# The diagonal product of a Mamba-2 layer in fp32 instead of three bf16 products

**Trace summary.** The page is one execution under the profiler, slowest core; times in us unless marked ns, Lnnn a source line. Parts: engine busy times, 40 slices in busy tenths (PEclk is TensorE's granted clock), DMA queues, the critical chain, the costliest instruction groups (busy, mean ns, idle before and its releaser), DMA issues.

```text
span 1934.0 us, 33050 instructions
## 1 busy us (share of the span) xinstructions
PE 1774.6 (92%) x10664; PEld 1362.3 (70%) x10792; DVE 1450.4 (75%) x1945; ACT 1512.6 (78%) x2278; POOL 1133.9 (59%) x840
## 2 busy tenths in 40 slices
PE   5799999999999999998677999999999999999876
PEld 3577777777777777766556777777777777777654
DVE  5668778787878777776667787877878777877765
ACT  3888888888888888887248888888888888888841
POOL 3366666566656666555334666666656676666551
PEclk9999999999999999999789999999999999999987
DMA  4112111212112211111221211222121121211110
GB/s 137 60 51 73 67 67 44 77 61 77 62 49 72 72 66 47 69 50 45 88 82 54 73 67 50 72 67 71 40 77 67 72 67 44 93 50 66 45 54 23
DMA packets 48827, 124.15 MB, mean 64 GB/s; under 512 B 15136, under 2 KB 15648, under 8 KB 40336
## 3 DMA queue, kind: packets, MB, share of 16 engines
q1 hardware_dynamic: 48784, 123.60, 18.7%
HBM read 120.39 MB, written 2.88 MB: 64 GB/s over the span
## 4 chain that ended last, share of the span: by engine, by line
ACT 33%; DVE 28%; issue 22%; PE 10%; DMA 3%; POOL 1%; DVEq 1%; ACTq 1%; SPq 1%; POOLq 0%
DVE conv L1224 14%; ACT L829 5%; ACT L934 4%; ACT mix_hi L944 4%; ACT decay L934 3%; ACT wg_hi L800 3%; DVE mix L1351 3%; DMA load_raw<-w_out 3%; ACT y_sq L1007 2%; ACT xs_hi L940 2%; PE ring L504 2%; ACT yt_hi L1002 2%; PE ring L505 2%; PE ring L506 2%; ACT conv L819 2%
## 5 line engine op out<-in xcount | busy, mean ns | idle before, releaser
L1224 DVE SCALAR_TENSOR_TENSOR conv<-ring,par,conv 128x511 f32<-128x511 f32 (+2 forms) x480 | 356.4, 746 | 55.9 <-ACT conv L819 44.3
L1129 POOL TENSOR_TENSOR y<-y_sum,gate 128x512 f32<-128x512 f32 x128 | 167.6, 1309 | 307.7 <-DVE y_sum L1381 285.5
L1069 POOL TENSOR_TENSOR tile_lo<-tile_raw,tile_hi 128x512 fp32r<-128x512 f32 x162 | 234.9, 1458 | 183.2 <-ACT tile_hi L792 183.2
L1351 DVE SCALAR_TENSOR_TENSOR mix<-decay,gram 128x1024 f32<-128x1024 f32 x128 | 236.1, 1844 | 77.5 <-ACT decay L934 77.1
L504 PE MATMUL ring<-xn_hi,tile_hi 128*128 128x512 f32 x648 | 274.3, 423 | 13.3 <-POOL tile_lo L1069 9.2
L1357 DVE TENSOR_TENSOR mix_lo<-mix,mix_hi 128x1024 bf16<-128x1024 f32 x128 | 197.0, 1539 | 84.9 <-ACT mix_hi L944 84.7
L506 PE MATMUL ring<-xn_hi,tile_lo 128*128 128x512 f32 x648 | 256.0, 395 | 0.0
L505 PE MATMUL ring<-xn_lo,tile_hi 128*128 128x512 f32 x648 | 255.0, 393 | 0.0
L504 PE MATMUL ring<-wg_hi,xn_hi 128*128 128x512 f32 x536 | 220.9, 412 | 4.7 <-POOL wg_lo L1077 3.1
L504 PE MATMUL ring<-wo_hi,yt_hi 128*128 128x512 f32 x512 | 216.3, 422 | 2.8 <-DVE yt_lo L1409 2.8
L825 ACT ACTIVATE x_cm<-conv 128x512 f32<-128x512 f32 x128 | 80.7, 631 | 175.5 <-DVE conv L1224 174.1
(11 more groups left out here) (180 smaller groups left out, 4506.0 us busy)
## 6 DMA issues: line engine op xcount, KB each, us to landing
tile_raw<-w_xbc SPq DMA_DIRECT2D x160, 256.0 KB, 2.6
load_raw<-w_gate SPq DMA_DIRECT2D x32, 1024.0 KB, 4.9
load_raw<-w_out SPq DMA_DIRECT2D x32, 1024.0 KB, 4.9
part<-x_in SPq DMA_DIRECT2D x2, 1024.0 KB, 5.7
rows_rhs<-cum_rows SPq DMA_DIRECT2D x128, 6.0 KB
rows_lhs<-cum_rows SPq DMA_DIRECT2D x128, 6.0 KB
load_raw<-w_base SPq DMA_DIRECT2D x2, 1024.0 KB, 4.9
x_cm<-x_in SPq DMA_DIRECT2D x2, 1024.0 KB, 5.2
```

The source lines that it names most:

```text
L1069: nc.gpsimd.tensor_tensor(tile_lo[:, slot, :], tile_raw[:, slot, :], f(tile_hi[:, slot, :]), ALU.subtract).then_inc(tile_lo_done, 1)
L1129: nc.gpsimd.tensor_tensor(y[:, :], y_sum[:, :], gate[:, s % 2, :], ALU.mult).then_inc(y_done, 1)
L1224: ins = nc.vector.scalar_tensor_tensor(out=total[:, d:SEQ], in0=ring[:, bank, 0:SEQ - d], scalar=par[:, o + 3 - d:o + 4 - d], in1=total[:, ...
L1351: nc.vector.scalar_tensor_tensor(out=mix[:, :, :], in0=decay[:, :, :], scalar=1.0, in1=gram[:, c:c + 1, :].to_broadcast([P, HALF_HEADS, P] ...
```

**Old kernel.**

| | before |
|---|---|
| time, median of 3 runs | 1931.85 us (1930.9 to 1932.79) |
| profiled execution, own time | 1935.81 us |
| its span | 1934.0 us |
| granted TensorE clock, mean | 0.978 |
| PE busy | 1774.6 us (92%) |
| ACT busy | 1512.6 us (78%) |
| DVE busy | 1450.4 us (75%) |
| POOL busy | 1133.9 us (59%) |
| mix_hi copy (ACT, L944) | x128, 135.1 us, 1056 ns each |
| xs_hi copy (ACT, L940) | x128, 79.5 us, 621 ns each |
| mix_lo subtraction (DVE, L1357) | x128, 197.0 us, 1539 ns each |
| xs_lo subtraction (POOL, L1111) | x128, 185.9 us, 1452 ns each |

**Reference program.**

```python
xs  = x * dt[..., None]
L   = jnp.exp(segment_sum(Ac))
Gm  = jnp.einsum('bcihn,bcjhn->bhcij', C, B)
Y_diag = jnp.einsum('bhcij,bcjhd->bcihd', Gm * L, xs)
states = jnp.einsum('bckhn,bhck,bckhd->bchdn', B, decay_states, xs)
...
y = (Y_diag + Y_off).reshape(b, l + pad, NH, HD) + D_res
y = y[:, :l].reshape(b, l, DIN) * jax.nn.silu(gate)
```

**Patch.** The diagonal product takes `mix` and `xs` as they are, in fp32, one matmul for each head. The four operations that made the bf16 halves, their semaphores and their buffers are gone. Two small buffers take over the one other use of the old ones, the mask rows that are written once before the loop.

```diff
-        mix_hi = sb("mix_hi", [P, HALF_HEADS, P], BF16)
-        mix_lo = sb("mix_lo", [P, HALF_HEADS, P], BF16)
+        mask_rhs = sb("mask_rhs", [P, HALF_HEADS, P], BF16)
+        mask_lhs = sb("mask_lhs", [P, P], BF16)
         xs = sb("xs", [P, HALF_CH])
-        xs_hi = sb("xs_hi", [P, HALF_CH], BF16)
-        xs_lo = sb("xs_lo", [P, HALF_CH], BF16)
...
-                        pe.wait_ge(mix_lo_done, done(b, g, s))
-                        pe.wait_ge(xs_lo_done, done(b, g, s))
+                        pe.wait_ge(mix_done, done(b, g, s))
+                        pe.wait_ge(xs_done, done(b, g, s))
                         for j in range(HALF_HEADS):
                             cols = slice(j * HEAD_DIM, (j + 1) * HEAD_DIM)
-                            for m, xx in ((mix_hi, xs_hi), (mix_hi, xs_lo), (mix_lo, xs_hi)):
-                                last = nc.tensor.matmul(ps_y[:, cols], m[:, j, :], xx[:, cols], start=False,
-                                                        stop=(m is mix_lo), skip_group_check=True)
+                            last = nc.tensor.matmul(ps_y[:, cols], mix[:, j, :], xs[:, cols], start=False, stop=True,
+                                                    skip_group_check=True)
                         last.then_inc(ydiag_ready, 1)
...
-                def hi_xs(g, s):
-
-                    act.wait_ge(xs_done, done(b, g, s))
-                    act.wait_ge(ydiag_ready, done(b, g, s, 1))
-                    nc.scalar.activation(xs_hi[:, :], xs[:, :], ACT.Copy).then_inc(xs_hi_done, 1)
-
-                def hi_mix(g, s):
-                    act.wait_ge(mix_done, done(b, g, s))
-                    nc.scalar.activation(mix_hi[:, :, :], mix[:, :, :], ACT.Copy).then_inc(mix_hi_done, 1)
...
-                def lo_xs(g, s):
-                    pool.wait_ge(xs_hi_done, done(b, g, s))
-                    nc.gpsimd.tensor_tensor(xs_lo[:, :], xs[:, :], xs_hi[:, :], ALU.subtract).then_inc(xs_lo_done, 1)
...
-                def lo_mix(g, s):
-                    dve.wait_ge(mix_hi_done, done(b, g, s))
-                    nc.vector.tensor_tensor(mix_lo[:, :, :], mix[:, :, :], mix_hi[:, :, :],
-                                            ALU.subtract).then_inc(mix_lo_done, 1)
```

More of the change, by code:

```diff
@@ L208, in layer_kernel @@
         diff_done, decay_done = sem("diff_done"), sem("decay_done")
-        mix_done, mix_hi_done, mix_lo_done = sem("mix_done"), sem("mix_hi_done"), sem("mix_lo_done")
-        x_turned, xs_done, xs_hi_done, xs_lo_done = sem("x_turned"), sem("xs_done"), sem("xs_hi_done"), sem("xs_lo_done")
+        mix_done = sem("mix_done")
+        x_turned, xs_done = sem("x_turned"), sem("xs_done")
         dx_done = sem("dx_done")
@@ L427, in load_masks @@
                     sp.dma_start(rows_rhs[rows, slot, :],
-                                 mix_hi[0:P:2, :, :].rearrange("p h i -> p (h i)")).then_inc(masks_in, 16)
-                    sp.dma_start(rows_lhs[rows, slot, :], mix_lo[0:P:2, 0, :]).then_inc(masks_in, 16)
+                                 mask_rhs[0:P:2, :, :].rearrange("p h i -> p (h i)")).then_inc(masks_in, 16)
+                    sp.dma_start(rows_lhs[rows, slot, :], mask_lhs[0:P:2, :]).then_inc(masks_in, 16)
             load_first(0)
@@ L847, in hi_turned @@
                                      ACT.Copy).then_inc(turned_hi, 1)
-            for q in (decay_done, xs_hi_done, mix_hi_done, sq_done, yt_hi_done):
+            for q in (decay_done, sq_done, yt_hi_done):
                 act.sem_inc(q, CREDIT)
@@ L972, in _ @@
                 make_decay(0, 0)
-                hi_xs(0, 0)
                 first_scale(HALF_0_TILES)
-                hi_mix(0, 0)
                 first_scale(HALF_0_TILES + 1)
@@ L995, in body @@
                         if not is_last(last, s):
-                            hi_xs(g, s + 1)
                             silu_gate(ring_no(b, g, ("gate", s), last), ring_slot(b, ("gate", s), last), (s + 1) % 2)
@@ L1012, in body @@
                             hi_load(wg_hi, load_no(b, g, 2 * h + 1), range(1))
-                        if not is_last(last, s):
-                            hi_mix(g, s + 1)
                         if s >= CHUNKS and not last:
@@ L1078, in lo_load @@
                 last.then_inc(gate_lo_done, 1)
-            pool.sem_inc(xs_lo_done, CREDIT)
             pool.sem_inc(y_done, CREDIT)
@@ L1107, in make_xd @@
                                                 ALU.mult).then_inc(xd_done, 1)
-                def lo_xs(g, s):
-                    pool.wait_ge(xs_hi_done, done(b, g, s))
-                    nc.gpsimd.tensor_tensor(xs_lo[:, :], xs[:, :], xs_hi[:, :], ALU.subtract).then_inc(xs_lo_done, 1)
                 pool.wait_ge(cum_exps, 2 * b + 2)
                 make_xd(0, 0)
-                lo_xs(0, 0)
                 n = tile_no(b, 0, 0, 0, False)
@@ L1141, in body @@
                             make_xd(g, s + 1)
-                            lo_xs(g, s + 1)
                         if s == CHUNKS - 2:
@@ L1262, in sum_out @@
                                                in1=acc[:, c, :], op0=ALU.mult, op1=ALU.add).then_inc(acc_done, 1)
-            for q in (mix_done, mix_lo_done, xs_done, yt_lo_done):
+            for q in (mix_done, xs_done, yt_lo_done):
                 dve.sem_inc(q, CREDIT)
@@ L1284, in _ @@
                 nc.vector.tensor_copy(rows_lhs[:, slot, :], mix[:, 0, :])
-            nc.vector.tensor_copy(mix_lo[:, 0, 0:1], ident[:, 0:1])
-            nc.vector.tensor_tensor(mix_lo[:, 0, 1:P], ident[:, 1:P], ident[:, 0:P - 1], ALU.add)
-            nc.vector.tensor_scalar(mix_hi[:, :, :], tri[:, None, :].to_broadcast([P, HALF_HEADS, P]),
+            nc.vector.tensor_copy(mask_lhs[:, 0:1], ident[:, 0:1])
+            nc.vector.tensor_tensor(mask_lhs[:, 1:P], ident[:, 1:P], ident[:, 0:P - 1], ALU.add)
+            nc.vector.tensor_scalar(mask_rhs[:, :, :], tri[:, None, :].to_broadcast([P, HALF_HEADS, P]),
                                     -1.0, FAR, ALU.add, ALU.mult).then_inc(masks_made, 1)
@@ L1362, in _ @@
                 first_tap(HALF_0_TILES)
-                lo_mix(0, 0)
                 first_tap(HALF_0_TILES + 1)
@@ L1418, in body @@
                                 link(nc.vector.bn_stats(stats[:, c - 1, :], acc[:, c - 1, :]))
-                        if not is_last(last, s):
-                            lo_mix(g, s + 1)
                         if h == 1:
```

**Outcome.** The edit cost 6.5% of the run time.

With the diagonal product in fp32 the kernel took 2056.93 us (median of 4 runs, 2055.82 to 2057.57) against 1931.73 us before: ratio 1.0647, 95% interval 1.0629 to 1.0666, 125 us slower.

What follows compares the result with a forecast made beforehand. The prediction took TensorE to bound the inner loop. From 1931.85 us it added 136 us for the fp32 product and took off 45 us of shorter waits, giving 2023 us, between 1975 and 2065 us.

Steps and rivals of the forecast that it cites:

- TensorE bounds the loop: Inner loop: TensorE is the limit, idle only 30.66 and 39.84 of 1640 us in two stretches, while the other engines have slack.
- The cost of the product: Diagonal product: 16 fp32 matmuls at 1.76 us replace 24 bf16 at 0.70 us, adding 1.06 us per step, 136 us.
- fp32 weight loads set the pace: Diagonal product: full 128x128 loads keep each fp32 matmul near 0.11 us, though only 64 columns move.
- strongest way to a time that is not slower: Diagonal product: pace follows 64 columns, 0.055 us per matmul; adds 23 us, gives back 45, about 1910 us; chance of faster 0.05.
- What is given back: TensorE's waits in the loop: of 70 us idle about 45 us go, as ScalarE reaches yt_hi sooner and VectorE is freer.
- the one repeated wait in the loop: TensorE in the two loop stretches: the only wait that repeats is for yt_lo, 44.1 us in all.

**Why the prediction was right on the outcome, and where it missed.**

The forecast was 2023 us with a range of 1975 to 2065, and slower at 0.93. Measured were 2056.93 us against 1931.73 before: slower, inside the range, 34 us above the named time.

**The main cause of the slowdown is TensorE's work.** The loop is bound by TensorE, and in each step 16 fp32 matmuls with their 16 weight loads take 1.73 us where 24 bf16 matmuls took 0.70 us. That is 1.03 us in each of 128 steps, 132 us; the change cost 125 us. With the fp32 matmuls alone, every conversion still running, the kernel took 2043.18 us, 112 us more than before.

**TensorE bounds the loop: right.** It was read from stretches of the loop in which TensorE was idle for 70 of 1640 us. With the change ScalarE, VectorE and GpSimd lost 174 to 181 us of busy time each, and the kernel got slower.

**The cost of the product, forecast at 136 us: right, 132 measured.** The step that carried it was that fp32 weight loads set the pace and 64 moving columns are as dear as 128. The forecast took the pace from one fp32 product of 128 columns, at 0.11 us for each of its two records. That row could not tell the loads from the columns, as at 128 columns both come to about 0.11 us; the step was an assumption, said as one, and it held. With 32, 64 and 128 columns the average pace was 0.106, 0.108 and 0.111 us; only the first interval of a row followed the columns (0.03, 0.06 and 0.11 us), and all later ones were 0.112 us. Halving the loads, and the matmuls with them, at equal columns took 111 us off (1946.34 us); halving the columns at equal loads took 2 us off (2054.97 us). The forecast's strongest way to a time that is not slower, a pace that follows the columns, is refuted by these two. That it is the load, and not some other cost of each pair of load and matmul, fits the starts of the loads, 0.111 us apart, but no run took the pair apart.

The Trainium skill, page "TensorE: Matmul & The Clock Gate", section "LDWEIGHTS (loading the stationary operand)", gives a load as columns divided by 1.2 in ns; an estimate from it is 107 ns for 128 columns. The fp32 pace of 0.108 us on average, 0.112 us within a row, lies within about 5% of it. The same page, section "Weight-path perf modes — Fast Weight Load (FWL) and DoubleRow", says that the faster load is used for 128 weights of a type other than fp32; the bf16 matmuls of the kernel before, 0.029 us apart with a load each, are in line with that.

**What is given back, forecast at 45 us: wrong, 7 us.** This is the term that missed. It is the net of 28 us of shorter waits and 21 us of new ones. The reading was that the wait for `yt_lo` (the low half of the turned y, made by VectorE from ScalarE's `yt_hi`), 44.1 us, would mostly go, because ScalarE has no xs_hi copy in front of yt_hi any more and VectorE is freer. It was also said to be the one repeated wait in the loop. Of the 44.1 us, 40.5 lay in the stretches that were looked at, and so did 26 waits for `tile_lo` (the low half of a weight tile, made by GpSimd) with 8.3 us in all. These were overlooked, and they are the ones that grew.

The mechanism missed as well. With the fp32 product alone and all four operations kept, the wait for yt_lo was already down from 44.1 to 32.8 us; without them it was 30.9 us. With the bf16 product kept and the four operations gone it was 28.9 us. Either half of the change brings nearly the whole return, and behind the longer product the removed work added 1.9 us. Two things stood in the place of the forecast 45 us.

First, the total of that wait was taken as if all of it could shrink. It fell only to 30.9 us. About 15 us of the rest lie in the last group of each sequence (the waits of 895 to 972 us add to 7.8 us, and the second sequence repeats them). They were 7.7 us in each before, so the change did nothing for them. Only the first two steps of such a group have a tile projection between the transposes of y and the need for yt_lo, so that in the others the chain of copy and subtraction lies bare (5.6 of the 7.8 us). Another 15 us are the first step of the other 14 groups, 1.20 us in most; in these 14 groups the wait fell from 28.6 us. There VectorE makes yt_lo only behind mix, and mix is stretched to 3.43 us by GpSimd's subtraction for wo_lo, the low half of output weights. The timeline after, VectorE and GpSimd and the TensorE matmul that waits:

```profile
658.61 3.29 POOL L1110 TENSOR_TENSOR wo_lo<-load_raw,wo_hi 128x1024 fp32r<-128x1024 f32 x1 [1.69 <-ACT wo_hi L809]
659.56 3.43 DVE L1324 SCALAR_TENSOR_TENSOR mix<-decay,gram 128x1024 f32<-128x1024 f32 x1
660.34 0.59 ACT L984 ACTIVATE yt_hi<-ps_y 128x512 fp32r<-128x512 f32 x1
...
662.91 0.68 DVE L1376 TENSOR_TENSOR yt_lo<-ps_y,yt_hi 128x512 fp32r<-128x512 f32 x1
663.64 0.55 PE L659 MATMUL ps_y<-ident,dx 128*128 128x128 f32 x3 [1.20 <-DVE yt_lo L1376]
```

yt_hi is done at 660.93, and yt_lo starts two microseconds later, once mix ends.

Second, the removal made a new wait. In a step TensorE needs tile_lo (GpSimd) right after the transposes of y. Without the four operations mix (VectorE) more often starts ahead of tile_lo; whichever of the two starts second is held up by about 1 us, and then that is tile_lo, which TensorE waits for. Of the 162 tile_lo operations 28 took over 1.9 us before, 56 with the fp32 product alone, and 72 with the whole change. The mean went from 1458 to 1720 ns. So removing the four operations from the kernel that had the fp32 product already cost 14 us (2043.18 to 2056.93); the time between the transposes of y and the tile projection grew by 0.96 us per group of 8 steps, 15 us in 16 groups. Beside the bf16 product the same removal gave 17 us (1914.95 us against 1931.5). Starting mix only when tile_lo is done, one wait more on VectorE and nothing else, took the changed kernel to 2020.75 us, 36 us less; tile_lo was then at 1288 ns, and none took over 1.9 us. That this is near the 2023 us of the forecast is coincidence; the forecast did not name the mechanism. That the whole change came out inside the forecast range, 34 us above the named time, is owed to the term for the product and to the width of the range, not to the term for the waits.

The ledger in us per kernel, from the middle groups of 8 steps times 16: product +132; shorter waits elsewhere 16 x -1.8 = -28; new waits for tile_lo 16 x 1.3 = +21. The sum is +125. Over the two whole profiled executions it is +132, -32 and +20, which is 120 us, the difference of their own times (1935.81 and 2055.82 us). Why mix starts earlier in relation to tile_lo was read from the timelines and not isolated: it could be VectorE being free of mix_lo or ScalarE's decay coming sooner, and the longer product alone moves it too (28 to 56 stretched tile_lo). No run told these apart.

The Trainium skill, page "SBUF — State Buffer", section "Terms", says of the shared port pair that VectorE and GpSimd take turns for one pair of SBUF ports by an exclusive lock held for the whole instruction, and that the loser blocks. The trace agrees in the durations: mix ran from 570.25 to 571.59 us and tile_lo, begun at 570.48, ended at 572.74, 1.15 us behind it.

**What to carry to other kernels.**

Splitting fp32 operands into bf16 halves costs other engines work but can be far cheaper on TensorE when few columns move past each weight load: here three bf16 matmuls per head took 0.087 us (3 x 0.029) and one fp32 product 0.216 us (2 x 0.108). Before trading them, ask which engine bounds the loop, and price an fp32 product of up to 128 columns by its loads, not by its columns. With more columns the columns count again: the fp32 matmul records with 512 columns just ahead of the product started 0.43 us apart.

A total of waits is not a reserve: look at where in the loop each one stands and what ends it before promising any of it. And when work is taken off VectorE or GpSimd, look for pairs of their operations whose order flips; the one that TensorE needs should go first, if need be by a wait.

**What the runs showed of the hardware.**

- fp32 matmul records with a 128x128 load each came every 0.112 us at 32, 64 and 128 moving columns alike, but for the first interval of a row (0.03, 0.06 and 0.11 us). With 512 columns, in the two records of the state product just ahead, it was (566.52 - 565.66) / 2 = 0.43 us for each record. bf16 matmuls with 64 columns and a load each came every 0.029 us.
- VectorE and GpSimd held each other up by nearly whole operations: mix took 1.23 us alone and 2.18 to 3.43 us when it began under a GpSimd subtraction, tile_lo 1.29 us alone and 2.26 us when it began under mix. In the steps shown the second ended 1.07 to 1.15 us behind the first.
- The worth of removing four operations changed its sign with the length of the product beside them: 17 us gained beside the bf16 product, 14 us lost beside the fp32 product.
